# A macaron block on eight cores: where ScalarE changes between its gate table and its exponential table

**Profile.** How to read it: one execution, slowest core, us unless ns; L and a number is a source line. 1 busy time by engine, 2 the same in 40 slices (tenths; PEclk the granted TensorE clock), 3 DMA queues, 4 the chain that set the end, 5 groups by cost and what they waited for, 6 DMA issues and landing times. The chain is left out here.

```text
span 223.8 us, 4080 instructions; the slowest of 8 cores (221.0 to 223.8 us)
## 1 busy us (share of the span) xinstructions
PE 184.4 (82%) x1330; PEld 146.9 (66%) x1330; DVE 179.9 (80%) x465; ACT 141.1 (63%) x280; POOL 123.7 (55%) x156
## 2 busy tenths in 40 slices
PE   0014698999998889889988789979998979999994
PEld 0013377999997877455754345434697969999893
DVE  4399959888987699896589678996589998999951
ACT  4548997686665148968457788986654364764520
POOL 1669678647589410775226435658452584776530
PEclk9999999999999999999999999997999999999999
DMA  5950000000000000000000000000000000000111
GB/s 155 241 179 0 3 0 0 3 1 0 3 0 0 1 4 0 0 3 0 0 0 3 0 3 1 0 4 0 3 0 1 0 3 0 23 3 23 50 50 47
DMA packets 4037, 4.52 MB, mean 20 GB/s; under 512 B 304, under 2 KB 3760, under 8 KB 4016
## 3 DMA queue, kind: packets, MB, share of 16 engines
q1 hardware_dynamic: 4016, 4.26, 6.5%
HBM read 3.21 MB, written 1.05 MB: 19 GB/s over the span
## 5 line engine op out<-in xcount | busy, mean ns | idle before, releaser
L729 PE MATMUL duo<-gu_hi,xT_hi 128*128 128x352 f32 x128 | 43.0, 337 | 1.1 <-DVE hb L929 1.1
L660 ACT ACTIVATE prob<-duo 128x768 f32<-128x768 f32 (+1 forms) x48 | 40.3, 884 | 5.2 <-PE duo L795 4.8
L730 PE MATMUL duo<-gu_lo,xT_hi 128*128 128x352 f32 x128 | 41.4, 325 | 0.0
L502 POOL TENSOR_TENSOR hb<-hb,h_rs 128x704 f32<-128x704 f32 x16 | 22.2, 1390 | 28.9 <-DVE h_rs L947 28.8
L523 POOL TENSOR_SCALAR_AFFINE_SELECT prob<-prob 128x512 f32<-128x512 f32 x32 | 20.5, 651 | 29.5 <-ACT prob L660 29.2
L732 PE MATMUL duo<-gu_hi,xT_lo 128*128 128x352 f32 x128 | 31.2, 325 | 0.0
L630 ACT ACTIVATE mags<-hb 128x352 f32<-128x352 f32 x32 | 15.0, 469 | 20.5 <-DVE hb L956 14.2
L729 PEld LDWEIGHTS duo<-gu_hi,xT_hi 128*128 128x128 f32 x128 | 24.5, 191 | 2.3 <-issue 1.9
L765 PE MATMUL near<-dn_hi,hT_hi 128*128 128x256 f32 x80 | 23.3, 291 | 2.4 <-DVE xT_lo L923 1.0
L730 PEld LDWEIGHTS duo<-gu_lo,xT_hi 128*128 128x128 f32 x128 | 24.4, 191 | 0.0
L809 PE MATMUL near<-prob,vext 128*32 128x512 f32 (+3 forms) x256 | 22.2, 449 | 1.6 <-POOL prob L523 0.9
(11 more groups left out here) (127 smaller groups left out, 455.8 us busy)
## 6 DMA issues: line engine op xcount, KB each, us to landing
out<-x SPq DMA_DIRECT2D x8, 128.0 KB, 1.7
w_src<-in_L_ffn_w_down SPq DMA_DIRECT2D x2, 352.0 KB, 8.9
x<-in_L_attn_x SPq DMA_DIRECT2D x2, 256.0 KB, 5.7
x<-in_L_attn_x SPq DMA_DIRECT2D x1, 512.0 KB, 9.3
w_src<-in_L_ffn_w_gate SPq DMA_DIRECT2D x1, 384.0 KB, 3.2
w_src<-in_L_ffn_w_up SPq DMA_DIRECT2D x1, 384.0 KB, 7.6
w_src<-in_L_ffn_w_gate SPq DMA_DIRECT2D x1, 256.0 KB, 6.5
w_src<-in_L_ffn_w_up SPq DMA_DIRECT2D x1, 256.0 KB, 6.9
```

The lines of the kernel that those rows point to most:

```text
L502: pool.tensor_tensor(h, h, per_block(h_rs[:, i % 2, :], HB), ALU.mult).then_inc(q["h_norm"], 1)
L660: act.activation(prob[k][:, 2 * hp:2 * hp + 2, :], duo[hp][:, :, 0:width], ACT.Exp, scale=float(HD) ** -0.5).then_inc(at["probs"], 1)
L729: pe.matmul(o, hi[:, k, :], gu_hi[:, k, col:col + HALF], start=(k == 0), stop=False)
L730: pe.matmul(o, hi[:, k, :], gu_lo[:, k, col:col + HALF], start=False, stop=False)
```

**Starting point.**

- time, median of 3 runs: 225.68 us (225.27 to 225.71)
- the profiled execution: 225.57 us
- its span, slowest core (7): 223.8 us
- spans of the 8 cores: 221.0 to 223.8 us
- TensorE (PE) busy: 184.4 us, 82%
- VectorE (DVE) busy: 179.9 us, 80%
- ScalarE (ACT) busy: 141.1 us, 63%
- GpSimd (POOL) busy: 123.7 us, 55%

**Reference program.**

```python
def fp4_quant_dequant(x):
    xb = x.reshape(shape[:-1] + (shape[-1] // BLOCK, BLOCK))
    scale = jnp.max(jnp.abs(xb), axis=-1, keepdims=True) / 6.0
    ...
    q = _GRID[idx] * jnp.sign(xn) * scale
    return q.reshape(shape)

gate = fp4_linear(x, w_gate)
y = fp4_linear(x, w_up)
h = jax.nn.silu(gate) * y
return fp4_linear(h, w_down)
...
w = jnp.einsum('bhqd,bhkd->bhqk', q, k) / jnp.sqrt(jnp.asarray(hd, x.dtype))
w = jnp.where(causal[None, None, :, :], w, mask_value)
w = jax.nn.softmax(w, axis=-1)
out = jnp.einsum('bhqk,bhkd->bhqd', w, v)
...
x = x + 0.5 * _L0_ffn_ref(_layernorm(x, axis=-1), L0_ffn_w_gate, L0_ffn_w_up, L0_ffn_w_down)
x = x + _L0_attn_ref(_layernorm(x, axis=-1))
x = x + 0.5 * _L0_ffn_ref(_layernorm(x, axis=-1), L0_ffn_w_gate, L0_ffn_w_up, L0_ffn_w_down)
```

**Change tried.** Three activations whose result nothing reads.

A step `switch` is added to ScalarE. It computes one column of a new tile that nothing reads: a Silu value as the engine's first step, an Exp value between `gate_right:7` and `q_hi:1`, and a Silu value between `exps:47` and `x_mags:5`. Nothing else moves. The diff without the lines of the order table that are only wrapped anew:

```diff
     x_hi:4 h_mags:2 w_lo:11 gate_left:3 gate_right:3 h_mags:3 h_hi:0 h_mags:4 x_hi:5 h_lo:0 gate_left:4 h_mags:5
...
-    values:0 gate_right:7 q_hi:1 exps:0 exps:1 exps:2 q_hi:2 h_mags:12 exps:3 exps:4 exps:5 h_mags:13 h_hi:5
...
+    values:0 gate_right:7 switch:1 q_hi:1 exps:0 exps:1 exps:2 q_hi:2 h_mags:12 exps:3 exps:4 exps:5 h_mags:13
...
-    q_hi:15 center:11 exps:40 exps:41 x_mags:4 exps:42 exps:43 exps:44 exps:45 x_hi:8 exps:46 exps:47 x_mags:5
...
+    exps:39 q_hi:15 center:11 exps:40 exps:41 x_mags:4 exps:42 exps:43 exps:44 exps:45 x_hi:8 exps:46 exps:47
+    switch:2 x_mags:5 gate_left:8 x_hi:9 x_hi:10 gate_right:8 center:12 center:13 gate_left:9 center:14 x_hi:11
...
         shift = sb("shift", [P, TPS])
+        unused = sb("unused", [P, 3])
...
+            def switch(k):
+
+                act.activation(unused[:, k:k + 1], neg_half[:, 0:1], ACT.Exp if k == 1 else ACT.Silu)
+
             act.wait_ge(const_ready, 3)
+            switch(0)
             act.activation(neg_ident[:, :], ident[:, :], ACT.Copy, scale=-1.0).then_inc(neg_ident_ready, 1)
```

More of the change, by code:

```diff
@@ L98 @@
     h_lo:3 x_hi:6 h_mags:9 x_hi:7 gate_left:6 h_hi:4 h_mags:10 gate_right:6 h_lo:4 gate_left:7 q_hi:0 h_mags:11
-    values:0 gate_right:7 q_hi:1 exps:0 exps:1 exps:2 q_hi:2 h_mags:12 exps:3 exps:4 exps:5 h_mags:13 h_hi:5
-    exps:6 h_mags:14 q_hi:3 h_mags:15 exps:7 exps:8 q_hi:4 exps:9 exps:10 exps:11 h_hi:6 h_hi:7 exps:12 q_hi:5
-    exps:13 q_hi:6 exps:14 exps:15 q_hi:7 exps:16 exps:17 exps:18 exps:19 exps:20 exps:21 q_hi:8 exps:22 exps:23
-    q_hi:9 values:1 exps:24 exps:25 q_hi:10 exps:26 exps:27 q_hi:11 exps:28 exps:29 exps:30 q_hi:12 exps:31
@@ L103 @@
-    exps:32 center:8 center:9 q_hi:13 exps:33 exps:34 center:10 exps:35 q_hi:14 exps:36 exps:37 exps:38 exps:39
-    q_hi:15 center:11 exps:40 exps:41 x_mags:4 exps:42 exps:43 exps:44 exps:45 x_hi:8 exps:46 exps:47 x_mags:5
-    gate_left:8 x_hi:9 x_hi:10 gate_right:8 center:12 center:13 gate_left:9 center:14 x_hi:11 gate_right:9
-    h_mags:16 center:15 gate_left:10 h_mags:17 gate_right:10 x_mags:6 gate_right:11 gate_left:11 h_hi:8 x_hi:12
-    x_mags:7 h_lo:8 x_hi:13 h_mags:18 h_mags:19 gate_left:12 h_mags:20 gate_right:12 h_mags:21 x_hi:14
@@ L108 @@
-    gate_left:13 h_hi:9 h_mags:22 gate_right:13 h_lo:9 h_mags:23 gate_left:14 h_hi:10 x_hi:15 h_mags:24
+    values:0 gate_right:7 switch:1 q_hi:1 exps:0 exps:1 exps:2 q_hi:2 h_mags:12 exps:3 exps:4 exps:5 h_mags:13
+    h_hi:5 exps:6 h_mags:14 q_hi:3 h_mags:15 exps:7 exps:8 q_hi:4 exps:9 exps:10 exps:11 h_hi:6 h_hi:7 exps:12
+    q_hi:5 exps:13 q_hi:6 exps:14 exps:15 q_hi:7 exps:16 exps:17 exps:18 exps:19 exps:20 exps:21 q_hi:8 exps:22
+    exps:23 q_hi:9 values:1 exps:24 exps:25 q_hi:10 exps:26 exps:27 q_hi:11 exps:28 exps:29 exps:30 q_hi:12
@@ new lines @@
+    exps:31 exps:32 center:8 center:9 q_hi:13 exps:33 exps:34 center:10 exps:35 q_hi:14 exps:36 exps:37 exps:38
+    exps:39 q_hi:15 center:11 exps:40 exps:41 x_mags:4 exps:42 exps:43 exps:44 exps:45 x_hi:8 exps:46 exps:47
+    switch:2 x_mags:5 gate_left:8 x_hi:9 x_hi:10 gate_right:8 center:12 center:13 gate_left:9 center:14 x_hi:11
+    gate_right:9 h_mags:16 center:15 gate_left:10 h_mags:17 gate_right:10 x_mags:6 gate_right:11 gate_left:11
+    h_hi:8 x_hi:12 x_mags:7 h_lo:8 x_hi:13 h_mags:18 h_mags:19 gate_left:12 h_mags:20 gate_right:12 h_mags:21
@@ L109 @@
+    x_hi:14 gate_left:13 h_hi:9 h_mags:22 gate_right:13 h_lo:9 h_mags:23 gate_left:14 h_hi:10 x_hi:15 h_mags:24
     gate_right:14 h_lo:10 h_mags:25 h_mags:26 h_hi:11 h_mags:27 gate_right:15 gate_left:15 h_mags:28 h_lo:11
@@ L661, in exps @@
                                scale=float(HD) ** -0.5).then_inc(at["probs"], 1)
+            def switch(k):
+                act.activation(unused[:, k:k + 1], neg_half[:, 0:1], ACT.Exp if k == 1 else ACT.Silu)
             act.wait_ge(const_ready, 3)
+            switch(0)
             act.activation(neg_ident[:, :], ident[:, :], ACT.Copy, scale=-1.0).then_inc(neg_ident_ready, 1)
-            stages = dict(w_mags=w_mags, w_hi=w_hi, w_lo=w_lo, center=center, moments=moments, x_mags=x_mags, x_hi=x_hi,
+            stages = dict(switch=switch, w_mags=w_mags, w_hi=w_hi, w_lo=w_lo, center=center, moments=moments, x_mags=x_mags, x_hi=x_hi,
                           gate_left=lambda i: gate(i, 0), gate_right=lambda i: gate(i, 1),
```

**Estimate beforehand.** The prediction took what ScalarE would otherwise do in each table load's 1.28 us as what counts. Its terms, -0.1 at the first gate, +0.5 and +0.1 at attention's start and end, gave +0.5, 226.2 us, range 225.2 to 227.0.

**Effect.** Slower: a run takes 0.86% more time than it did.

| | before | after |
|---|---|---|
| median of 20 runs, us | 225.07 | 226.97 |
| profiled execution, us | 225.57 | 226.54 |
| slowest core's span in it, us | 223.8 | 224.8 |
| ratio of after to before | | 1.0086, 95% interval 1.0067 to 1.0105 |

The ratio says +1.9 us.

What follows compares the result with a forecast made beforehand.

Steps and rivals of the forecast that it cites:

- First gate: Load of 1.28 us ahead of the first gate falls away, little of it on the path: 0.1 us gained.
- Start of attention: Moved load makes the query copy 0.9 us late and the second exponential 0.7 late; the first, 0.45 early, buys nothing.
- About 0.5 of it survives: In attention, ScalarE and VectorE near full hand work to each other; about 0.5 us of the 0.7 delay remains.
- strongest rival: Attention's gaps soak up the 0.7, exponentials gain 0.45, first gate's load gone: 225.1 us; faster by over 0.2%: chance 0.17.
- the ring: In attention, engines handing work to each other in a circle, with ScalarE and VectorE taken as near full.
- End of attention: New load delays x's magnitudes about 1.4 us, VectorE about 0.8; TensorE waits for the late tile anyway: 0.1 us lost.
- the sum: Whole kernel: -0.1 + 0.5 + 0.1 = +0.5 us, giving 226.2 us.

**Why the prediction was wrong, and what the change costs.**

The main cause of the loss is the early exponential. It puts a table load of 1.28 us ahead of a query copy that others wait for. With that one activation added alone to the kernel before, the time was 1.0071 of it (1.0042 to 1.0099); with it alone taken out of the change, 1.0025 (0.9999 to 1.005); the whole change measured 1.0086 (1.0067 to 1.0105), 226.97 against 225.07 us, and 1.0056 (1.0031 to 1.0081) when it was measured again. The loss comes in two parts: the delay itself, and more stretches in which TensorE runs at half its clock. The prediction had the first part and not the second: it said 226.2 us, +0.5, with 227.0 at the most. That 226.97 us lies just inside its range of 225.2 to 227.0 is luck: the range stood on 225.68 us for the kernel before, the median of three runs, and over 20 runs that kernel took 225.07. The added time is 1.9 us, where the range had room for 1.3.

- **First gate, predicted 0.1 us gained: nothing.** With only the load ahead of the first gate taken away, the way from the first matmul to the first query copy took 68.62 us instead of 68.58, and ScalarE waited 1.14 us for GpSimd where it had loaded. The reading was right (ScalarE idles just behind it); of the gain nothing is seen.

- **Start of attention, the query copy 0.9 us late, the second exponential 0.7 us late: right.** From the first query copy to the second it is 3.06 us before and 3.98 after, to the second exponential 6.07 and 6.73, to the third query copy 7.74 and 8.39: 0.65 us. The first exponential started earlier relative to the first copy, by 0.5 us (4.96 to 4.46 on the slowest core), and ScalarE then waited 1.23 us for the second score. An early start of a thing whose successor is late buys nothing.

- **"About 0.5 of it survives": all of it does.** From the third query copy to the end of the last exponential the cores at full clock took 64.96 to 65.19 us before and 65.07 to 65.16 after. The many short waits of attention soaked up none of the 0.65 that can be seen beside this spread. The reason given, that ScalarE and VectorE are near full there, was a loose reading: the page before has them at 4 to 9 and 5 to 9 tenths in the slices of attention. The strongest rival (the ring soaks up the delay and the time falls to 225.1) falls with it.

- **End of attention, 0.1 us lost: 0.26, as 0.54 less 0.28.** I looked at the turn of the late tile on TensorE, which indeed waited for nothing. But GpSimd's list has the late tile's product ahead of the last add of the attention output, and the moments of the last four tiles wait for that add: they start 5.93 us behind the last exponential before (164.65 - 158.72) and 6.47 after (165.91 - 159.44). Of these 0.54 us 0.28 come back 48 us behind the last exponential: there a ScalarE step starts 0.37 us behind the VectorE result it waits for in the kernel before and 0.09 in the changed one. That gain is not the late gate value's own: with only the early exponential added the way from the last exponential to the last copy of h took 57.46 us, with only the unread gate value behind the last exponential 58.00, in the whole change 57.98, and before 57.72. Why either added activation moves that step is not shown.

- **The step that failed: the sum had no term for TensorE's clock.** The delays add up to 0.65 + 0.54 - 0.28 = 0.91 us, and the cores at full clock became slower by about that: 221.7 to 222.6 us on the chip that ran both kernels (+0.9), 221.8 to 222.4 against the other chip's runs of the kernel before (+0.6). But the time is that of the slowest of eight cores, and its median span rose by more: by 1.7 us (223.4 to 225.1) in the first measurement, with the early exponential alone by 1.3, where its cores at full clock lost 0.5. What is left, 1.1 and 0.8 us, is my estimate of the clock's part. Its size is uncertain: where the change was measured again the slowest core lost 1.1 us (223.7 to 224.8) and only 0.2 is left. That the clock fell more often is not in doubt. The mean clock was 0.9974 and 0.9971 before and 0.9918 to 0.9928 in the three measurements with the early exponential; 71% of the cores had no low-clock stretch before, 33% with the change (44% when measured again), 32% with the early exponential alone, 79% with it taken out. A low-clock stretch mostly lasts 3.4 us at a granted clock of 0.50, the lower level of 1.2 GHz, and a core's median span is 0.8 to 1.6 us longer with each. It was there to be read: the page before showed a slice of the clock at 7 tenths, and the three cores with a clock of 0.992 took 223.0 to 223.8 us, the five at 1.000 took 221.0 to 222.1. A change that makes TensorE wait at a new place should have had a price for it.

- **What the clock answers to.** The early exponential makes TensorE wait 0.59 us for VectorE ahead of the second score, at 89.5 us. On some cores the clock falls between 91.9 and 93.9 us, which it did on no core of a kernel without the early exponential (0 of 32 profiled) and on 6 of 24 with it. When TensorE did four matmuls without use in that wait, and the delay stayed (8.39 us), no stretch began there on 8 cores, and the mean clock over 96 cores and runs rose from 0.9928 to 0.9960; before it is 0.9971. So the new wait of TensorE has a part in it: filling it alone gave back 0.0032 of the 0.0043 of clock that the change had cost. The Trainium skill, "TensorE: Matmul & The Clock Gate", section "Part 1: The HAM clock gate", says that the gate is set by how busy TensorE has been recently. By that rule filling the wait helps, and these runs agree. In time the filled kernel was 1.0039 of before and the change on the same chip 1.0056; the intervals (1.0012 to 1.0066, 1.0031 to 1.0081) overlap, so the gain in time is not shown, only the one in clock.

- **What stays open.** Most low stretches begin between 148.6 and 151.9 us, close to TensorE waits of 0.5 and 0.8 us that the kernel before has too. They were on 16 of the 32 cores of the four profiled executions with the early exponential (the repeat and the filled one among them), and on 5 of 32 of those without. Why the same waits call the low clock more often when they come 0.65 us later was not tried. Each count is from single profiles of 8 cores, so it is rough.

The unread activation takes 0.20 us, as estimated, and the load costs ScalarE 1.28 us and no more: the last gate ended at 86.47, the load started at 86.49, and the next activation at 87.78. The Trainium skill, "ScalarE: Activation LUTs", section "What ACT_TABLE_LOAD costs", states about 1283 ns for the load, as measured here, and some 1380 ns of draining beside it. By that, as an estimate, the query copy would be 2.3 us late (0.9 + 1.38) instead of 0.9. The traces show no such part, and the measurement decides.

**What to carry to other kernels.**

A table load can be moved by an unread activation, and it should go into time in which ScalarE has nothing that others wait for: ask not when the first exponential starts but which result stands behind the load in ScalarE's list, and when the last member of the group that needs it can start. A load that already sits in front of a long wait (here 2.13 us ahead of the first gate of the second pass) is free where it is; moving it forward put it ahead of work that counts. Where the profile shows any stretch of low clock, give every new wait of TensorE a second price, estimated from the difference between the spans of cores with and without such a stretch, and remember that the slowest of eight cores is the one that collects them.

**What the runs showed of the hardware that was not expected.**

- Low-clock stretches of TensorE were found in every kernel. They lasted 3.4 us, on five of the 64 profiled cores 6.8 or 10.2, and began close to waits of 0.4 to 1.0 us, while TensorE was otherwise at work. Cores that ran the same instructions on the same waits differed: 2 of 8 cores fell at 92 us and 6 did not in one execution.
- No load was needed ahead of the moments' Square, Identity and Copy activations with the gate table loaded from the start: three loads in all in the changed kernel, four before.
- Short stretches between fixed events agree across cores within 0.1 us (7.72 to 7.79 us from the first to the third query copy before), a long one across cores at full clock within 0.25 (64.96 to 65.19 us), while the cores' absolute times spread by over 1 us. Differences of 0.1 us can be read from short stretches and not from times since the start.
- One ScalarE step late in the second pass started 0.37 us behind the VectorE result it waits for on all 16 cores of two kernels with 280 ScalarE instructions, and 0.09 to 0.10 us behind it on all 48 cores of the executions with 281 or 282. An instruction that nothing reads can move a step 120 us later by 0.28 us; the cause is open.
